# Embedding stage: the convolution of the preceding batch, whole after two tiles or in five pieces between tiles

## The chip, the core and the metric

The program runs on one NeuronCore of a Trainium2 chip. The core has five engines that run side by side and meet only at semaphores: TensorE (PE in the rows, its weight loads PEld), VectorE (DVE), ScalarE (ACT), GpSimd (POOL) and SyncE (SP). The metric is the device time of one execution in microseconds (us), the median of several executions.

## What is computed

The reference is a small language-model tower: an embedding, two attention layers and two mixture-of-experts layers, each on a normalised copy of the running sum `h`. Only the first stage matters here. It takes 16 x 1024 token numbers, gathers for each the 9 neighbouring rows of an embedding table (64 numbers each), and contracts them with a 9 x 64 x 64 weight:

```python
offsets = jnp.arange(-(KSIZE // 2), KSIZE // 2 + 1)
idx = jnp.clip(x[..., None] + offsets, 0, INP_SIZE - 1)
gathered = emb[idx]
out = jnp.einsum('btkh,ohk->bto', gathered, W) + b
```

The layers that follow (`h = h + attention(layernorm(h))` and three more of that kind) take `h` and, per row of it, the mean and the variance.

## The kernel before

All stages stand in `build`, one after the other, each in a block of its own: the next begins when every engine has left the one before. The embedding is `emit_embedding`. It loops over 16 batches of 1024 tokens, and each batch is 8 tiles of 128 tokens. A window of 9 x 64 = 576 numbers belongs to each token.

The five engines each have their own list of instructions, written out by hand, and run it strictly in that order. No scheduler reorders anything. In the order of the data:

- POOL gathers the windows of tile `t` into `win[:, t, :]` (L244), 8 gathers a batch. A gather waits until the tile's previous content has been transposed (`win_free`).
- PE turns each tile by five 128 x 128 transposes into the PSUM buffer `psT[t % 2]` (L262). I call this group T0, T1, ... T7. It waits for the gather (`landed[t]`) and for the copy that emptied the same PSUM buffer two tiles earlier (`t_read[t % 2]`).
- ACT copies the even tiles (L317) and DVE the odd ones (L365) from PSUM into `winT[par]`, one of two buffers that alternate by batch.
- PE convolves the preceding batch from the other `winT` buffer into `psC` (L273): 5 chunks of the 576 numbers, each chunk two matmuls, for the lower and upper half of the tokens, whose outputs lie in partitions 0 to 63 and 64 to 127. The last chunk uses 64 rows of the array, the others 128. The profile records two instructions for each of these matmuls, so 20 a batch.
- ACT adds the bias and copies `psC` to `cT` (`copy_conv`, L307). PE transposes this back by four transposes into `psO` (`transpose_back`, L282).
- DVE copies `psO` to `h` and makes the mean and the centred values (`take_output`, L349 to L354). ACT squares them (`square`, L312). DVE sums the squares (`measure_variance`, L360).

`body(b, par)` is one batch of an engine's list. `turns` writes batch 0, a loop of 7 turns with two batches each, and batch 15. At the end the convolution and output of batch 15 follow alone.

Of the kernel before, what the change touches and what calls it, by code (L numbers as in the profile page):

```python
# [29 lines left out]
P = 128  # L30
NB, T, D = 16, 1024, 64
TILES = T // P
# [7 lines left out]
HALF = 512  # L40
# [101 lines left out]
def batch(tensor, b):  # L142

    return tensor[:, bass.ds(b * TILES, TILES)]


def wide(ap, n):

    return ap.unsqueeze(2).to_broadcast([ap.shape[0], ap.shape[1], n])
# [25 lines left out]
def emit_embedding(nc, x, table, w, bias, h_sb, stats, ident, later):  # L175
    mean, var = stats[:, 0, :], stats[:, 1, :]
    WIN = KS * D
    CHUNKS = 5
    starts = [0, 128, 256, 384, WIN - P]
    with ExitStack() as ctx:  # L180
# [5 lines left out]
        winT = [sb(f"winT{i}", [P, CHUNKS, T]) for i in range(2)]  # L186
        w_sb = sb("conv_w", [P, CHUNKS, D])
# [4 lines left out]
        psC = ctx.enter_context(nc.psum_tensor("psC", [P, HALF], F32))  # L192
# [12 lines left out]
        conv_done = s("conv_done")  # L205
# [16 lines left out]
        @block.sync  # L222
        def _(sp):
            sp.dma_start(xi[:, :].rearrange("p (b t) -> p b t", t=TILES),
                         x.rearrange("b (p t) -> p b t", t=TILES)).then_inc(x_loaded, 16)
            sp.dma_start(w_sb[:, 0:4, :], w[0:4 * P, :].rearrange("(c p) o -> p c o", p=P)).then_inc(w_loaded.sem, 16)
            sp.dma_start(w_sb[D:P, 4, :], w[4 * P:WIN, :]).then_inc(w_loaded.sem, 16)
            for half in (slice(0, D), slice(D, P)):
                sp.dma_start(b_col[half, :], bias.unsqueeze(1)).then_inc(b_loaded.sem, 16)
            for weights in later:  # L230
                weights.start(sp)
# [19 lines left out]
        @block.tensor  # L251
        def _(pe):
            for q in (*t_read, out_read):
                q.open(pe)
            pe.wait_ge(w_loaded.sem, w_loaded.take(32))

            def transpose(b, t, first):
                pe.wait_ge(landed[t], b * 16 + 16)
                read = t_read[t % 2]
                pe.wait_ge(read.sem, read.take())  # L260
                for c in range(CHUNKS):
                    last = nc.tensor.transpose(psT[t % 2][:, c * P:(c + 1) * P],  # L262
                                               win[:, t, starts[c]:starts[c] + P], ident[:, :])
                    if c == 0 and not first:
                        last.then_inc(win_free.sem, 1)
                last.then_inc(t_done[t % 2].sem, 1)

            def convolve(par):

                for c in range(CHUNKS):  # L270
                    lo = 0 if c < CHUNKS - 1 else D
                    for half in range(2):
                        last = nc.tensor.matmul(psC[half * D:(half + 1) * D, :], w_sb[lo:P, c, :],  # L273
                                                winT[par][lo:P, c, half * HALF:(half + 1) * HALF], start=(c == 0),
                                                stop=(c == CHUNKS - 1), skip_group_check=True)
                last.then_inc(conv_done.sem, 1)

            def transpose_back():
                pe.wait_ge(cT_ready.sem, cT_ready.take())
                pe.wait_ge(out_read.sem, out_read.take())  # L280
                for j in range(TILES // 2):
                    last = nc.tensor.transpose(psO[:, j * P:(j + 1) * P], cT[:, j * P:(j + 1) * P], ident[:, :])  # L282
                last.then_inc(out_done.sem, 1)

            def body(b, par, prev=True, settle=True):
                for t in range(TILES):
                    transpose(b, t, first=(not prev and t == 0))
                    if t == 1 and prev:
                        convolve(1 - par)
                    if t == 4 and prev:  # L290
                        transpose_back()
                if settle:
                    for q in (w_loaded, *t_read, cT_ready, out_read):
                        q.settle(pe)
            turns(pe, body)
            for read in t_read:
                pe.wait_ge(read.sem, read.take())
            convolve(1)
            transpose_back()

        @block.scalar
        def _(act):
            act.wait_ge(b_loaded.sem, b_loaded.take(32))

            def copy_conv():
                act.wait_ge(conv_done.sem, conv_done.take())
                nc.scalar.activation(cT[:, :], psC[:, :], ACT.Identity, bias=b_col[:, :],  # L307
                                     scale=1.0).then_inc(cT_ready.sem, 1)

            def square():  # L310
                act.wait_ge(centred_done.sem, centred_done.take())
                nc.scalar.activation(centred[:, :, :], centred[:, :, :], ACT.Square).then_inc(squared.sem, 1)  # L312

            def body(b, par, prev=True, settle=True):
                for t in range(0, TILES, 2):
                    act.wait_ge(t_done[0].sem, t_done[0].take())
                    nc.scalar.activation(winT[par][:, :, t * P:(t + 1) * P],  # L317
                                         psT[0][:, 0:CHUNKS * P].rearrange("p (c n) -> p c n", c=CHUNKS),
                                         ACT.Copy).then_inc(t_read[0].sem, 1)
                    if t == 0 and prev:  # L320
                        copy_conv()
                if prev:
                    square()
                if settle:
                    for q in (b_loaded, t_done[0], conv_done, centred_done):
                        q.settle(act)
            turns(act, body)
            copy_conv()
            square()

        @block.vector
        def _(dve):
            dve.wait_ge(x_loaded, 16)

            nc.vector.tensor_scalar(rows[:, :], xi[:, :], float(-(KS // 2)), float(VOCAB - 1 + KS // 2),
                                    ALU.max, ALU.min).then_inc(clipped, 1)
            dve.wait_ge(clipped, 1)
            nc.vector.tensor_scalar(xi[:, :], rows[:, :], float(PAD - KS // 2), None, ALU.add).then_inc(clipped, 1)
            dve.wait_ge(clipped, 2)
            nc.vector.tensor_copy(rows[:, :], xi[:, :]).then_inc(rows_ready, 1)  # L340

            def link(ins):
                ins.then_inc(e_chain.sem, 1)
                dve.wait_ge(e_chain.sem, e_chain.take())

            def take_output(b):

                dve.wait_ge(out_done.sem, out_done.take())
                nc.vector.tensor_copy(batch(h_sb, b).rearrange("p (g j) d -> p g j d", g=2),  # L349
                                      psO[:, :].rearrange("p (j g d) -> p g j d", g=2, d=D)).then_inc(out_read.sem, 1)  # L350
                dve.drain()
                link(nc.vector.reduce_sum(batch(mean, b), batch(h_sb, b), AX.X))
                link(nc.vector.tensor_scalar(batch(mean, b), batch(mean, b), 1.0 / D, None, ALU.mult))
                nc.vector.tensor_tensor(centred[:, :, :], batch(h_sb, b), wide(batch(mean, b), D),  # L354
                                        ALU.subtract).then_inc(centred_done.sem, 1)

            def measure_variance(b):

                dve.wait_ge(squared.sem, squared.take())
                nc.vector.reduce_sum(batch(var, b), centred[:, :, :], AX.X)  # L360

            def body(b, par, prev=True, settle=True):
                for t in range(1, TILES, 2):
                    dve.wait_ge(t_done[1].sem, t_done[1].take())
                    nc.vector.tensor_copy(winT[par][:, :, t * P:(t + 1) * P],  # L365
                                          psT[1][:, 0:CHUNKS * P].rearrange("p (c n) -> p c n", c=CHUNKS)
                                          ).then_inc(t_read[1].sem, 1)
                    if t == 5 and prev:
                        take_output(b - 1)
                if prev:  # L370
                    measure_variance(b - 1)
                if settle:
                    for q in (t_done[1], out_done, e_chain, squared):
                        q.settle(dve)
            turns(dve, body)
            take_output(NB - 1)
            measure_variance(NB - 1)
# [1555 lines left out]
```

## Time and profile before

| | us |
|---|---|
| median of 3 runs | 3276.28 (3274.23 to 3278.04) |
| profiled execution, span | 3282.4 |
| PE busy | 2989.1 (91%) |
| DVE busy | 2140.1 (65%) |
| ACT busy | 2013.9 (61%) |
| POOL busy | 1099.1 (33%) |

The span runs from the first to the last recorded instruction of one profiled execution, and is the only time that the profile has of that execution. It is 6.1 us above the median of the unprofiled runs. The embedding takes roughly the first 244 us of it. The "PEclk" column is the granted clock of TensorE as a share of 2.4 GHz: 1.00 is 2.4 GHz, 0.50 is 1.2 GHz. Times in a timeline row are start and length in us, and the square bracket tells how long the engine sat idle before and what ended that. The recorded end of a matmul includes its way through the array, so two matmuls that follow closely overlap in the record.

### The profile page before, as it was taken

The numbers are of one execution on the slowest core, as the hardware profiler recorded it, in microseconds if no ns is written. First come the engines' busy times: TensorE is split into PE (matmuls) and PEld (weight loads), VectorE is DVE, ScalarE is ACT, GpSimd is POOL, SyncE is SP. The second block draws the span as 40 slices with busy tenths as digits, with TensorE's granted clock in tenths as the row PEclk, the third lists the DMA queues.
The fourth block names the chain that finished last, engine by engine and source line by source line (L and its number), as shares of the span: only waits on it lengthen the run. The fifth ranks groups of instructions, "written<-read, shape, count | busy, mean of one in ns | idle before, by whom it ended". The sixth has DMA issues, their size and how long they took to land. (4 is left out here: it accounts for less than half of the span.)

```text
span 3282.4 us, 49153 instructions
## 1 busy us (share of the span) xinstructions
PE 2989.1 (91%) x18838; PEld 1128.4 (34%) x18838; DVE 2140.1 (65%) x3042; ACT 2013.9 (61%) x2973; POOL 1099.1 (33%) x1030
## 2 busy tenths in 40 slices
PE   6876999999999999999995899999997999999475
PEld 3432333333333333333332233333332554545221
DVE  3444888888888889888887333434342455555667
ACT  2224888888888888888885355555554333343153
POOL 5533223332233222333222233333332222222266
PEclk9986999999999999999997899999998999999788
DMA  7541111111111111111110000000000000000011
GB/s 193 173 124 34 31 34 38 38 34 30 32 38 38 29 29 38 38 38 29 29 39 1 1 0 0 0 0 0 0 0 1 1 0 0 0 0 0 0 52 52
DMA packets 59959, 99.67 MB, mean 30 GB/s; under 512 B 22849, under 2 KB 24002, under 8 KB 59906
## 3 DMA queue, kind: packets, MB, share of 16 engines
q1 hardware_dynamic: 48130, 56.99, 6.9%
q0 software_dynamic: 11776, 41.97, 4.4%
q8 instruction: 33, 0.54, 0.1%
q14 instruction: 20, 0.16, 0.0%
HBM read 44.37 MB, written 4.19 MB: 15 GB/s over the span
## 5 line engine op out<-in xcount | busy, mean ns | idle before, releaser
L716 DVE TENSOR_REDUCE nmax<-ring 128x1 f32<-128x1024 f32 x1024 | 1189.1, 1210 | 121.9 <-PE ring L653 120.8
L766 ACT ACTIVATE exps<-ring,nmax 128x1024 f32<-128x1024 f32 x1024 | 1140.2, 1114 | 201.0 <-DVE nmax L716 199.6
L667 PE MATMUL outT<-exps,vz 128*32 128x256 f32 x8192 | 640.7, 391 | 1.6 <-POOL vz L797 1.1
L653 PE MATMUL ring<-k_stack,q_stack 96*128 96x512 f16 x2048 | 618.6, 387 | 20.3 <-DMA k_stack<-split_lo 12.8
L1036 ACT ACTIVATE hid<-hps,b 128x1024 f32<-128x1024 f32 x256 | 285.2, 1114 | 315.4 <-PE hps L963 315.3
L797 POOL TENSOR_TENSOR vz<-v,rz 128x128 f32<-128x128 f32 x257 | 102.5, 399 | 1037.7 <-DVE rz L723 952.8
L667 PEld LDWEIGHTS outT<-exps,vz 128*32 128x32 f32 x8192 | 168.5, 108 | 419.7 <-issue 338.0
L1429 DVE TENSOR_SCALAR a<-sps 128x1024 f32<-128x1024 f32 x128 | 156.1, 1220 | 211.6 <-PE sps L1330 210.0
L1463 ACT ACTIVATE a<-a 128x1024 f32<-128x1024 f32 x128 | 135.3, 1057 | 252.5 <-DVE a L1429 252.5
L984 PE MATMUL yps<-hid,w 128*64 128x512 f32 x1024 | 276.9, 620 | 1.5
L653 PEld LDWEIGHTS ring<-k_stack,q_stack 96*128 96x128 f16 x2048 | 120.5, 98 | 456.9 <-ACT exps L766 314.4
L1090 POOL TENSOR_TENSOR acc<-acc,term 128x512 f32<-128x512 f32 x112 | 142.1, 1269 | 404.0 <-DVE term L1217 404.0
L1341 PE MATMUL ops<-a,v 128*128 128x512 f32 x512 | 243.5, 598 | 10.7 <-ACT a L1463 10.1
L1217 DVE SCALAR_TENSOR_TENSOR term<-yps,b,wb 128x512 f32<-128x512 f32 x112 | 84.0, 750 | 196.0 <-PE yps L984 169.8
L962 PE MATMUL hps<-xs,w1h 128*128 128x512 f16 x512 | 204.8, 400 | 5.2 <-issue 5.2
L963 PE MATMUL hps<-xs,w1l 64*128 64x512 f16 x512 | 202.7, 396 | 0.0
L766 ACT ACTIVATION_READ_ACCUMULATOR exps<-ring,nmax 128x1 f32 x1024 | 197.4, 193 | 0.0
L244 POOL DMA_INDIRECT win<-in_table,idx x128 | 121.6, 950 | 90.0 <-PE psT L262 65.1
L681 PE MATMUL ring<-xT,w_qkv 64*128 64x512 f32 x256 | 131.8, 637 | 16.3 <-ACT exps L766 14.8
L962 PEld LDWEIGHTS hps<-xs,w1h 128*128 128x128 f16 x512 | 49.2, 96 | 270.7 <-issue 270.7
L262 PE MATMUL psT<-ident,win 128*128 128x128 f32 x640 | 92.1, 285 | 52.7 <-DVE winT L365 27.4
L808 POOL TENSOR_TENSOR split_lo<-split_in,split_hi 128x1024 f16<-128x1024 f32 x64 | 136.5, 2133 | 5.0
(238 smaller groups left out, 3645.2 us busy)
## 6 DMA issues: line engine op xcount, KB each, us to landing
q_stack<-split_hi SPq DMA_DIRECT2D x256, 64.0 KB, 2.0
k_stack<-split_hi SPq DMA_DIRECT2D x256, 64.0 KB, 2.0
q_stack<-split_lo SPq DMA_DIRECT2D x128, 64.0 KB, 2.0
k_stack<-split_lo SPq DMA_DIRECT2D x128, 64.0 KB, 2.0
out_h<-h SPq DMA_DIRECT2D x16, 256.0 KB
win<-in_table,idx POOLq DMA_INDIRECT x128, 3.9
w1f<-in_m_w SPq DMA_DIRECT2D x2, 512.0 KB
w<-in_m_w SPq DMA_DIRECT2D x1, 512.0 KB
```

Source lines behind the costliest of these rows:

```text
L653: last = nc.tensor.matmul(tile[:, j * HALF:(j + 1) * HALF], q_st[e.group][:, e.head, e.tile * P:(e.tile + 1) * P], k_st[e.group][:, e.head ...
L667: last = nc.tensor.matmul(outT[h * DH:(h + 1) * DH, quarter], vz[:, e.n % EG, h * DH:(h + 1) * DH], e_sb[:, e.n % EG, h, quarter], start=f ...
L716: nc.vector.tensor_reduce(nmax[:, e.head:e.head + 1], ring[e.slot][:, :], axis=AX.X, op=ALU.max, negate=True).then_inc(max_done.sem, 1)
L766: nc.scalar.activation(e_sb[:, k, e.head, :], tile[:, :], ACT.Exp, bias=nmax[:, e.head:e.head + 1], scale=1.0, accum_out=zsum[:, k, e.head ...
L808: nc.gpsimd.tensor_tensor(lo[i][:, :], split_in[i][:, :], hi[i][:, :], ALU.subtract).then_inc(split_done.sem, 1)
L962: nc.tensor.matmul(hps[ht % 2][:, cols], w1h[:, ht, :], xs[par][:, cols], start=True, stop=False)
L963: last = nc.tensor.matmul(hps[ht % 2][:, cols], w1l[0:D, ht, :], xs[par][0:D, cols], start=False, stop=True)
L984: last = nc.tensor.matmul(yps[expert % 2][half * D:(half + 1) * D, :], w2_sb[:, ht, :], hid[ht % 2][:, half * HALF:(half + 1) * HALF], sta ...
L1036: nc.scalar.activation(hid[ht % 2][:, :], hps[ht % 2][:, :], ACT.Gelu, bias=b1_sb[:, ht:ht + 1], scale=1.0 / WS).then_inc(gelu_done.sem, 1)
L1090: step(nc.gpsimd.tensor_tensor(acc[:, :], acc[:, :], term[e % 2][:, :], ALU.add))
L1341: last = nc.tensor.matmul(ops_[:, cols], v_sb[par][:, m * P:(m + 1) * P], a_sb[m % 2][:, cols], start=(m == 0), stop=(m == TILES - 1), ski ...
L1429: nc.vector.tensor_scalar(a_sb[m % 2][:, :], sps[m % 2][:, :], 0.0, S1 ** -0.5, ALU.max, ALU.mult).then_inc(relu_done.sem, 1)
```

## The change

The convolution of the preceding batch is cut into its five chunks: one is issued after each of the tiles 1 to 5. The way back (`transpose_back`) moves from after tile 4 to after tile 7. On ACT `copy_conv` moves from after the copy of tile 0 to after the copy of tile 6. On DVE `take_output` moves from after the copy of tile 5 to after that of tile 7.

```diff
-            def convolve(par):
-
-                for c in range(CHUNKS):
-                    lo = 0 if c < CHUNKS - 1 else D
-                    for half in range(2):
-                        last = nc.tensor.matmul(...)
-                last.then_inc(conv_done.sem, 1)
+            def convolve(par, c):
+
+                lo = 0 if c < CHUNKS - 1 else D
+                for half in range(2):
+                    last = nc.tensor.matmul(...)
+                if c == CHUNKS - 1:
+                    last.then_inc(conv_done.sem, 1)
...
                 for t in range(TILES):
                     transpose(b, t, first=(not prev and t == 0))
-                    if t == 1 and prev:
-                        convolve(1 - par)
-                    if t == 4 and prev:
+                    if 1 <= t <= CHUNKS and prev:
+                        convolve(1 - par, t - 1)
+                    if t == TILES - 1 and prev:
                         transpose_back()
...
-            convolve(1)
+            for c in range(CHUNKS):
+                convolve(1, c)
             transpose_back()
...
-                    if t == 0 and prev:
+                    if t == 6 and prev:
                         copy_conv()
...
-                    if t == 5 and prev:
+                    if t == TILES - 1 and prev:
                         take_output(b - 1)
```

PE, one batch of the loop, before. `psT` takes the transposes of the tiles, `psC` the convolution, `psO` the way back:

```order
L262 MATMUL psT<-ident,win 128x128 x10
L273 MATMUL psC<-winT,conv_w 64x512 x10
L262 MATMUL psT<-ident,win 128x128 x15
L282 MATMUL psO<-ident,convT 128x128 x4
L262 MATMUL psT<-ident,win 128x128 x15
```

and the same batch now:

```order
L262 MATMUL psT<-ident,win 128x128 x10
L272 MATMUL psC<-winT,conv_w 64x512 x2
L262 MATMUL psT<-ident,win 128x128 x5
L272 MATMUL psC<-winT,conv_w 64x512 x2
L262 MATMUL psT<-ident,win 128x128 x5
L272 MATMUL psC<-winT,conv_w 64x512 x2
L262 MATMUL psT<-ident,win 128x128 x5
L272 MATMUL psC<-winT,conv_w 64x512 x2
L262 MATMUL psT<-ident,win 128x128 x5
L272 MATMUL psC<-winT,conv_w 64x512 x2
L262 MATMUL psT<-ident,win 128x128 x10
L282 MATMUL psO<-ident,convT 128x128 x4
```

The ten matmuls of the convolution, one piece before, are five pairs, and the way back is the last thing of the batch.

ACT, one batch of the loop, before and then now (`winT` is the copy of an even tile, `convT` that of the convolution, `e_centred` the square):

```order
L317 ACTIVATE winT<-psT 128x5x128
L307 ACTIVATE convT<-psC,conv_b 128x512
L317 ACTIVATE winT<-psT 128x5x128 x3
L312 ACTIVATE e_centred<-e_centred 128x512
```

```order
L318 ACTIVATE winT<-psT 128x5x128 x4
L308 ACTIVATE convT<-psC,conv_b 128x512
L313 ACTIVATE e_centred<-e_centred 128x512
```

The copy of the convolution stands behind that of tile 6 now, and the square behind it, with no tile copy between them.

DVE, one batch of the loop, before and then now (`winT` is the copy of an odd tile, `h` the output, the last `stats` the sum of squares):

```order
L365 COPY winT<-psT 128x5x128 x3
L349 ISA
L349 COPY h<-psO 128x512
L352 ISA
L352 TENSOR_REDUCE stats<-h 128x8
L353 TENSOR_SCALAR stats<-stats 128x8
L354 TENSOR_TENSOR e_centred<-h,stats 128x512
L365 COPY winT<-psT 128x5x128
L360 ISA
L360 TENSOR_REDUCE stats<-e_centred 128x8
```

```order
L366 COPY winT<-psT 128x5x128 x4
L350 ISA
L350 COPY h<-psO 128x512
L353 ISA
L353 TENSOR_REDUCE stats<-h 128x8
L354 TENSOR_SCALAR stats<-stats 128x8
L355 TENSOR_TENSOR e_centred<-h,stats 128x512
L361 ISA
L361 TENSOR_REDUCE stats<-e_centred 128x8
```

All four tile copies come ahead of the output now, and between output and sum of squares stands nothing.

## Rows read from the trace of the kernel before

**Rows 1.** Windows: start and end, length, busy us (instructions) per engine, PEclk, DMA share, GB/s.

```profile
20.00:243.80 223.80, 179.94 (x1009) 99.15 (x1009) 95.92 (x143) 63.86 (x96) 114.95 (x133) 0.93 0.57 167
243.80:3282.40 3038.60, 2805.18 (x17814) 1026.49 (x17814) 2042.66 (x2895) 1948.08 (x2876) 973.64 (x880) 0.95 0.08 20
```

**Rows 2.** Timeline of one batch: the end of its convolution, then the tiles, all engines.

```profile
111.58 0.14 PEld L273 LDWEIGHTS psC<-winT,conv_w 128*64 128x64 f32 x2 [0.28 <-issue]
112.01 0.14 PEld L273 LDWEIGHTS psC<-winT,conv_w 128*64 128x64 f32 x2 [0.28 <-issue]
112.96 0.20 PEld L273 LDWEIGHTS psC<-winT,conv_w 64*64 64x64 f32 x4 [0.81 <-issue]
113.97 1.31 PE L262 MATMUL psT<-ident,win 128*128 128x128 f32 x10
...
114.77 0.70 ACT L317 ACTIVATE winT<-psT 128x640 f32<-128x640 f32 x1
...
115.62 0.74 PE L262 MATMUL psT<-ident,win 128*128 128x128 f32 x5 [0.34 <-ACT winT L317]
116.20 0.60 PE L282 MATMUL psO<-ident,convT 128*128 128x128 f32 x4
...
116.63 1.35 PE L262 MATMUL psT<-ident,win 128*128 128x128 f32 x10
...
118.12 0.68 DVE L349 COPY h<-psO 128x512 f32 x1
118.35 1.28 PE L262 MATMUL psT<-ident,win 128*128 128x128 f32 x10 [0.37 <-DVE winT L365]
...
119.91 0.69 DVE L354 TENSOR_TENSOR e_centred<-h,stats 128x512 f32 x1
120.52 0.81 DVE L365 COPY winT<-psT 128x640 f32<-128x640 f32 x1
120.63 0.63 ACT L312 ACTIVATE e_centred<-e_centred 128x512 f32<-128x512 f32 x1 [1.91 <-DVE e_centred L354]
121.17 0.69 ACT L317 ACTIVATE winT<-psT 128x640 f32<-128x640 f32 x1
121.48 0.74 PE L262 MATMUL psT<-ident,win 128*128 128x128 f32 x5 [1.85 <-DVE winT L365]
```

**Rows 3.** Timeline: PE's convolutions of this and two neighbouring batches.

```profile
109.38 4.66 PE L273 MATMUL psC<-winT,conv_w 128*64 128x512 f32 x20
122.15 6.36 PE L273 MATMUL psC<-winT,conv_w 128*64 128x512 f32 x20
136.62 4.66 PE L273 MATMUL psC<-winT,conv_w 128*64 128x512 f32 x20
```

**Rows 4.** Windows as rows 1: 4.59 us from the start of a convolution.

```profile
40.42:45.01 4.59, 4.59 (x15) 1.44 (x16) 0.82 (x1) 0.00 (x0) 2.03 (x3) 0.63 0.76 236
109.38:113.97 4.59, 4.59 (x21) 1.25 (x21) 0.82 (x1) 0.00 (x0) 2.04 (x3) 1.00 0.73 228
231.91:236.50 4.59, 4.59 (x14) 1.74 (x16) 0.50 (x1) 0.00 (x0) 0.00 (x0) 0.63 0.00 0
```

**Rows 5.** Windows as rows 1: before and in two stretches at half clock.

```profile
95.55:98.96 3.41, 3.41 (x12) 0.98 (x8) 0.29 (x1) 0.00 (x0) 1.39 (x3) 0.50 0.80 238
119.45:122.86 3.41, 1.56 (x11) 0.87 (x11) 3.10 (x6) 1.22 (x2) 2.67 (x3) 1.00 0.74 238
122.86:126.27 3.41, 3.41 (x10) 0.97 (x8) 0.22 (x1) 0.00 (x0) 1.32 (x3) 0.50 0.78 223
```

**Rows 6.** Timeline of the end of the stage.

```profile
238.31 0.69 ACT L307 ACTIVATE convT<-psC,conv_b 128x512 f32<-128x512 f32 x1 [6.62 <-PE psC L273]
239.06 0.66 PE L282 MATMUL psO<-ident,convT 128*128 128x128 f32 x4 [0.79 <-ACT convT L307]
239.75 0.69 DVE L349 COPY h<-psO 128x512 f32<-128x512 f32 x1 [7.34 <-PE psO L282]
```

**Rows 7.** The gathers (L244, POOL), 27 to 229 us: issue to landing.

```profile
DMA to landing us min/median/max: 3.6/3.9/7.5
```

More of the change, by code:

```diff
@@ L266, in transpose @@
                 last.then_inc(t_done[t % 2].sem, 1)
-            def convolve(par):
-                for c in range(CHUNKS):
-                    lo = 0 if c < CHUNKS - 1 else D
-                    for half in range(2):
-                        last = nc.tensor.matmul(psC[half * D:(half + 1) * D, :], w_sb[lo:P, c, :],
-                                                winT[par][lo:P, c, half * HALF:(half + 1) * HALF], start=(c == 0),
-                                                stop=(c == CHUNKS - 1), skip_group_check=True)
-                last.then_inc(conv_done.sem, 1)
+            def convolve(par, c):
+                lo = 0 if c < CHUNKS - 1 else D
+                for half in range(2):
+                    last = nc.tensor.matmul(psC[half * D:(half + 1) * D, :], w_sb[lo:P, c, :],
+                                            winT[par][lo:P, c, half * HALF:(half + 1) * HALF], start=(c == 0),
+                                            stop=(c == CHUNKS - 1), skip_group_check=True)
+                if c == CHUNKS - 1:
+                    last.then_inc(conv_done.sem, 1)
             def transpose_back():
```

## Prediction

> **What bounds the kernel now.** I first split the span by stage [rows 1]. The embedding is 244 of 3282.4 us, and the diff touches nothing behind it, so all that can move lies in the stretch from 20 to 243.8 us. PE is busy 179.94 of those 223.80 us, more than any other engine (POOL 114.95, DVE 95.92, ACT 63.86). Then I read one batch as a timeline, to see which waits of PE are left [rows 2, 3].
>
> From one convolution's start to the next it is 122.15 - 109.38 = 12.77 us. PE waits three times in it: 0.34 us ahead of T4 for ACT's copy, 0.37 us ahead of T7 for DVE's copy, and 1.85 us ahead of the next T1. The last is the one to understand: DVE's copy of T7 started only at 120.52, because `take_output` (118.12 to 120.60) stood ahead of it. So PE is dense but for 2.6 us a batch, and the largest wait comes from the order on DVE.
>
> The second thing is the clock. The next interval is 136.62 - 122.15 = 14.47 us: the convolution that starts at 122.15 took 6.36 instead of 4.66 us [rows 3]. From 122.86 on it ran at 1.2 GHz, and in the stretch before PE had been busy 1.56 of 3.41 us [rows 5]. I asked for such a window at each of the 16 convolutions; 9 of them have a mean clock below 1.00 (first and last of these stand in [rows 4], with one undisturbed). Each costs 1.7 us, because a convolution has no slack: 9 x 1.7 = 15.3 us of the stage are clock.
>
> **The change part by part.** The work stays: 40 transposes, 20 convolution instructions, 4 transposes back. What changes is what PE waits for, and how often the array changes its shape.
>
> *Step sizes.* The four transposes back start at 116.20 and T5 at 116.63, so a transpose takes 0.43 / 4 = 0.108 us of PE's time and a tile 0.54. The two halves of a convolution chunk go side by side, as pairs, two pairs a chunk. Loads of consecutive pairs lie 112.01 - 111.58 = 0.43 us apart, so a chunk takes 0.86 and ten pairs 4.30. From the start of the undisturbed convolution to T2 it is 113.97 - 109.38 = 4.59, so 0.29 is something else; and T1 should end its five steps at 121.48 + 0.03 (restart) + 0.54 = 122.05 where the convolution starts at 122.15, 0.10 more. These 0.39 us belong to three changes of shape: 128 x 128 to 128 x 64, to 64 x 64 for the last chunk, and back to 128 x 128. That is 0.13 each. One of them can be seen by itself: the load of the 64 x 64 form waits until 112.96, 0.95 us after the load before it, where two pairs need 0.86.
>
> *Switches.* Before, a batch has 3. Now it has 10, into and out of each of five chunks. The direct change from 128 x 64 back to 128 x 128 isn't in the trace; its bounds are nothing and twice what its neighbours cost. I take 0.14 for every switch, since the three shown agree.
>
> The page "TensorEngine Tiling (Array Packing)" of the Trainium skill, section "Key Properties", speaks against this edit: going to another tiling mode empties the array first. By that rule each chunk between two tiles pays twice, and the rows agree, at 0.13 us a switch. Without a drain the added switches would be free, which is the case of one rival below.
>
> *Waits that go.* A chunk of 0.86 us and a tile between two uses of a PSUM buffer give each copy 1.4 us or more. ACT's copy needs 0.70 and 0.15 to hand back (it ends at 115.47, T4 starts at 115.62), DVE's 0.81 and the same, so the waits at T4 and T7 go. T1's goes too, since DVE now copies T7 before `take_output`.
>
> *Waits that come.* The output becomes a chain that begins at T6 and must end before the next batch's T2. PE's way back needs `copy_conv`, which stands behind ACT's copy of T6. DVE's `take_output` needs the way back. ACT's square needs `take_output`, and behind the square on ACT is queued the copy of the next T0, for which T2 waits. From T6's start to T2's start: tile to ACT's copy 0.80 (113.97 to 114.77), copy 0.70, `copy_conv` 0.69, hand-over 0.06 and way back to DVE 0.69 (239.00, 239.06, 239.75 [rows 6]), `take_output` 2.48 (118.12 to 120.60 [rows 2]), square and T0's copy 1.26 (to 121.86), hand-over 0.15. Sum 6.83 us.
>
> In that time PE has T6, T7, the way back, T0, T1 and chunk 0: 4 x 0.54 + 0.47 + 0.86 + 0.2 for switch and restarts = 3.7. So it waits 3.1 us: 1.2 at the way back (0.80 + 0.70 + 0.69 + 0.06 less the 1.08 of T6 and T7) and 1.9 at T2. That is more than the 2.6 us which go. Queued behind T2 are the chunks 1 to 4, and nothing else waits for them until the next T6. DVE's sum of squares and its copy of T1 end some 7.5 us after T6's start, ahead of T3.
>
> *The new period.* From T2 to T6 PE is dense: 4 x 0.54 + 4 x 0.86 + 8 switches x 0.14 = 2.16 + 3.44 + 1.12 = 6.72. With the chain, 6.83 + 6.72 = 13.55, say 13.6, against 12.77: +0.8 us a batch at full clock.
>
> *Sum at full clock.* 13 full intervals, from batch 2 to batch 15: 13 x 0.8 = +10.4. Batch 1 has no output ahead of it, so its T2 doesn't wait: 13.6 - 1.9 = 11.7 against 12.77, or -1.1. At the end the way from the last T1 to the last convolution is 0.64 (T1 and a switch) + 0.86 (chunk 0) + 2.0 to T2, 6.7 to T6 and 2.8 to the convolution (0.80 + 0.70 + 0.69 + 0.06 + 0.5) = 13.0 against 12.8: +0.2. Sum +9.5 us.
>
> *Clock.* The 9 falls lose their old places. Before, waits of 0.37 and 1.85 us stood 1.3 us apart ahead of the convolution [rows 2]. Now 1.2 and 1.9 us stand 2.6 us apart, spread further though larger in sum. The bounds are no fall and one in each of 15 batches. I take three, nearer to none: even before, 7 of 16 convolutions went undisturbed with the waits closer together, and a fall lengthens its batch, which moves the next wait. At 1.6 each, part of it over a wait, 4.8. The clock's balance is -15.3 + 4.8 = -10.5.
>
> *Edits at nothing.* Gathers: they land 3.9 us after their issue [rows 7], POOL is busy half of the stage, and a tile is needed again 12 us after it is freed. Uncovered, the slowest landing (7.5) would cost 7.5 - 3.9 = 3.6 us once, in the first batches. PE's counting at the loop's end now lies behind the way back, and so ahead of T0 and inside the 1.9 us that T2 waits.
>
> Total: +9.5 - 10.5 = -1.0 us on the span of 3282.4, so 3281.4, and as a difference on the median 3275.3. I say 3275.5. Its own range, two falls more or fewer (3.2) and 0.03 us a switch either way (0.03 x 7 x 15 = 3.2), is 3269 to 3282.
>
> **The rivals.**
> - *The clock falls at least as often as before.* The wait at T2 recurs each 13.6 us, and falls of before recur at 27.3 (122.86 - 95.55 [rows 5]), twice that: once wait and fall meet, they may meet in each batch, and what follows T2 is dense. For it: the waits are larger in sum. Against: a fall moves the next wait. From 9 falls on it decides: 3276.3 + 9.5 - 15.3 + 14.4 = 3284.9; with 15 it is 3294.5. Slower.
> - *Switches cost double* where a chunk of full height goes straight back to transposes, four times a batch: 4 x 0.14 x 15 = 8.4, so 3283.9. Against: the three shown agree.
> - *The added switches are free.* 7 x 0.14 x 15 = -14.7; a shorter dense part lets the clock fall oftener, say 6 times, +4.8: 3265.6. Against: the change from T1 to the convolution keeps 128 rows and shows 0.10.
> - *No fall at all*: 3276.3 + 9.5 - 15.3 = 3270.5.
> - *The change doesn't bring the chain*: waits go and none come. Then a batch is 8 x 0.54 + 0.47 + 4.30 + 10 x 0.14 = 10.5 us, and with no falls 3276.3 - 14 x 2.3 - 15.3 = 3229. It needs ACT's copy of T0 not to stand behind the square, but it does.
>
> **How the numbers follow.** The forecast has 0.60, the clock as often as before 0.17, double switches 0.07, free switches 0.07, no fall 0.08, no chain 0.01. What a measurement of this kernel can tell from no change is about 0.2%, 6.5 us, so 3269.7 to 3282.8. Inside lie 0.56 of the forecast, 0.04 of no fall and 0.02 of the first rival: 0.62. Faster: 0.02 + 0.04 + 0.07 + 0.01 = 0.14. Slower: 0.02 + 0.15 + 0.07 = 0.24. The range that leaves out 2 in 10 is 3266 to 3287.
>
> **What would show it.** Right: ten restarts of 0.10 to 0.15 us around the five pieces; in a batch one wait of about 1.2 us at the way back, ended by ACT, and one of about 1.9 us at T2, ended by ACT's tile copy; 13.6 us from T1 to T1 where the clock stays; about three falls; the stage's end at 240 to 246 us. Wrong: a wait at T3 to T7, waits for gathers, T2 not waiting, or more than six falls. If the span moves by more than the stage's end does, the cause lies outside of all this.

## The result and the profile after

| | changed | before | ratio, 95% interval |
|---|---|---|---|
| first timing, 20 runs each | 3285.22 (3272.53 to 3290.43) | 3276.25 (3268.44 to 3283.81) | 1.0021 (1.0011 to 1.0031) |
| second timing, 12 and 23 runs | 3280.22 (3273.97 to 3290.98) | 3280.14 (3272.87 to 3285.43) | 1.0007 (0.9996 to 1.0019) |

In the first timing the changed kernel is 0.21% slower (0.11 to 0.31%, or 3.6 to 10.2 us), clear of no change. The second timing says 0.07%, which its interval can't tell from nothing. (The ratio is worked out otherwise than from the two medians, and differs from theirs a little.) The time lies inside the range of the prediction (3266 to 3287), but the forecast of no change missed. Single executions of either kernel spread over 15 to 20 us, several times the effect. That spread turns out to be half of the story.

Here is one batch in the profiled execution of the changed kernel, from the convolution's fourth chunk to the next batch's T2, as timeline rows (POOL, weight loads and some rows of DVE and ACT left out). The first three rows come earlier: T6 and T7 of the batch ahead, then T0 and T1, and T2 of this batch:

```profile
105.62 1.31 PE L262 MATMUL psT<-ident,win 128*128 128x128 f32 x10
108.96 1.28 PE L262 MATMUL psT<-ident,win 128*128 128x128 f32 x10 [0.55 <-issue]
112.64 0.74 PE L262 MATMUL psT<-ident,win 128*128 128x128 f32 x5 [1.38 <-ACT winT L318]
...
116.71 1.08 PE L272 MATMUL psC<-winT,conv_w 128*64 128x512 f32 x4
117.72 0.76 PE L262 MATMUL psT<-ident,win 128*128 128x128 f32 x5
118.42 1.07 PE L272 MATMUL psC<-winT,conv_w 64*64 64x512 f32 x4
119.42 1.31 PE L262 MATMUL psT<-ident,win 128*128 128x128 f32 x10
120.22 0.70 ACT L318 ACTIVATE winT<-psT 128x640 f32<-128x640 f32 x1 [2.70 <-PE psT L262]
120.83 0.68 ACT L308 ACTIVATE convT<-psC,conv_b 128x512 f32<-128x512 f32 x1
121.56 0.66 PE L282 MATMUL psO<-ident,convT 128*128 128x128 f32 x4 [0.83 <-ACT convT L308]
122.39 0.69 DVE L350 COPY h<-psO 128x512 f32 x1 [0.79 <-PE psO L282]
123.24 1.08 PE L272 MATMUL psC<-winT,conv_w 128*64 128x512 f32 x4
123.98 0.24 DVE L354 TENSOR_SCALAR stats<-stats  x1
124.98 0.63 ACT L313 ACTIVATE e_centred<-e_centred 128x512 f32<-128x512 f32 x1 [3.47 <-DVE e_centred L355]
125.52 0.69 ACT L318 ACTIVATE winT<-psT 128x640 f32<-128x640 f32 x1
126.35 0.74 PE L262 MATMUL psT<-ident,win 128*128 128x128 f32 x5 [2.03 <-ACT winT L318]
```

Read the PE rows from 116.71 on first. A chunk and the tile behind it alternate: 116.71, 117.72, 118.42, 119.42. A chunk takes 1.01 us where its two pairs need 0.86, and a tile with a chunk behind it 0.70 where five transposes need 0.54. Each switch costs 0.15 us. Then follow the chain: T6 and T7 start at 119.42, ACT copies tile 6, then the convolution, PE does the way back at 121.56 (it waited), DVE makes the output, ACT squares it, and only then copies the T0 of the next batch (125.52), for which T2 waits 2.03 us. In every second batch (112.64) that wait is 1.38 us, because PE starts T0 later there: it sits idle for 0.55 us at the loop's end (108.96), for nothing that the profile shows. All waits of [rows 2] (0.34 at T4, 0.37 at T7, 1.85 at T1) are gone.

From 30 to 230 us PE's waits sum to this, changed kernel first and before second (who waits, for whom: us in total, times, longest):

```profile
PE psT L262 <- ACT winT L318: 23.9, 14, 2.0
PE psO L282 <- ACT convT L308: 11.6, 14, 0.8
PE psT L262 <- issue: 3.7, 7, 0.6
```

```profile
PE psT L262 <- DVE winT L365: 26.8, 29, 1.9
PE psT L262 <- ACT winT L317: 5.1, 15, 0.3
PE psT L262 <- issue: 3.3, 7, 0.6
```

The wait for DVE has become a wait for ACT, and the sum has grown from 35 to 39 us.

The stage as a window from the first T1 of batch 1 to its last instruction, then the rest of the program. The changed kernel, columns as in rows 1:

```profile
28.10:242.07 213.97, 169.17 (x979) 86.44 (x979) 97.00 (x140) 60.13 (x92) 112.33 (x128) 1.00 0.59 165
242.07:3285.06 3042.99, 2807.34 (x17814) 1024.61 (x17814) 2043.00 (x2896) 1948.93 (x2876) 973.92 (x880) 0.95 0.08 20
```

and the same of the execution of before on which the prediction rests:

```profile
26.98:243.53 216.55, 174.44 (x979) 94.73 (x979) 93.45 (x140) 61.63 (x92) 110.43 (x128) 0.93 0.55 163
243.53:3282.42 3038.89, 2805.18 (x17814) 1026.49 (x17814) 2042.66 (x2895) 1948.08 (x2876) 973.64 (x880) 0.95 0.08 20
```

In this pair the stage got 2.6 us shorter, not longer. The two stretches did not run at the same clock: PEclk is 0.93 before and 1.00 after. So the question for the runs: how much of the 9 stretches at 1.2 GHz that I had counted belongs to the kernel, and how much to that one execution?

### The profile page after: what moved, and what is told of

It reads as the page before. It is cut to its first block and busy times, and to the rows that moved or that the text cites. A ratio compares the mean times of both kernels' runs of the same rounds, so it can differ in the third digit from the quotient of the medians.

```text
span 3285.1 us, 49153 instructions
## 1 busy us (share of the span) xinstructions
PE 2986.6 (91%) x18838; PEld 1118.6 (34%) x18838; DVE 2144.0 (65%) x3042; ACT 2013.2 (61%) x2973; POOL 1101.4 (34%) x1030
## 5 line engine op out<-in xcount | busy, mean ns | idle before, releaser
L244 POOL DMA_INDIRECT win<-in_table,idx x128 | 122.0, 953 | 87.4 <-PE psT L262 66.1
L1307 POOL TENSOR_TENSOR a_ql<-a_q,a_qh 128x1024 f16<-128x1024 f32 x16 | 42.1, 2628 | 281.8 <-DVE a_qh L1439 281.8
```

## The experiments

**Both kernels again, unchanged.** The edit is none. What was expected of the kernel before:

> The kernel before, once more, unchanged. Theory A (the sample): the profiled execution of before, 3282.4 us, was slower than its median because TensorE's clock fell 9 times in its embedding stage, which is more than usual; then another profile shows fewer falls there (3 to 6), the stage ends near 235 to 239 us instead of 243.5, and the span lies near 3274. Theory B (behind the stage): the embedding always has about 9 falls and ends at 243 us; what made the changed kernel slower lies in the later stages. Then this profile shows 8 to 10 falls before 240 us and the stage's end at 242 to 245 us again, and the span differs from 3282 only in later stages.

and of a third profile of it:

> The kernel before, unchanged, a third profile. Theory A: the number of falls before 240 us is again a different one (9 and 4 so far), between 0 and 10, and the stage's end is 229.5 us plus 1.6 for each, within 1.5 us. Rival: the end of the stage doesn't follow the number of falls.

Measured, the same window in the two new profiles of before:

```profile
28.50:236.29 207.79, 165.62 (x979) 93.14 (x979) 93.50 (x140) 61.35 (x92) 109.91 (x127) 0.97 0.58 169
236.29:3268.74 3032.45, 2797.64 (x17814) 1023.73 (x17814) 2042.91 (x2895) 1948.16 (x2876) 973.61 (x880) 0.95 0.08 20
```

```profile
28.10:239.58 211.48, 169.35 (x979) 93.45 (x979) 93.47 (x140) 61.69 (x92) 110.31 (x128) 0.95 0.57 166
```

The window takes 216.55, 207.79 and 211.48 us at a mean clock of 0.93, 0.97 and 0.95, with 9, 4 and 6 stretches at 1.2 GHz in it. Take 1.7 off for each: 201.3, 201.0 and 201.3. The stage has one length at full clock, and the number of falls varies by execution. Theory A holds for the sample, though the span of the second profile, 3268.7, lies 5 us below what was expected. Against the kernel before of the same timing, this repeat of it has a ratio of 0.9998 (0.9985 to 1.0011). The rest of the program varies too, 3032.45 to 3038.89, in code that is the same.

Of the changed kernel was expected:

> The changed kernel, once more, unchanged. Theory A: its stage shows no or few falls again and ends at 241 to 244 us, since its period of 13.76 us a batch is set by the output chain and not by the clock; the ratio to before is 1.001 to 1.003. Theory B: the stage ends at 242 us and the time from there to the end is 3 to 5 us longer than in the kernel before, in each profile.

> The changed kernel, unchanged, a third profile. Theory: again no fall of the clock before 240 us, 213.9 us from the first T1 of batch 1 to the stage's end, as in two profiles so far, whatever the span. Rival: falls come in some executions here too, and the two profiles without were luck; then one or more fall before 240 us.

```profile
27.40:241.22 213.82, 169.04 (x979) 86.37 (x979) 97.05 (x140) 59.95 (x92) 111.82 (x128) 1.00 0.58 165
241.22:3276.63 3035.41, 2801.05 (x17814) 1023.79 (x17814) 2042.97 (x2895) 1948.26 (x2876) 973.73 (x880) 0.95 0.08 20
```

```profile
27.30:244.16 216.86, 172.20 (x979) 87.54 (x979) 96.98 (x140) 59.92 (x92) 112.11 (x128) 0.98 0.58 162
```

The ratio was to be 1.001 to 1.003 and is 1.0007 (0.9996 to 1.0019). The three profiles have 0, 0 and 2 falls in the stage; the third missed the expectation of none. Its 3.0 us over the others are the two falls at 1.5 each. So the stage takes 213.9 us at full clock, against 201.2: **12.7 us more**, and the clock gives part of it back: on the average of three profiles each, 6.3 falls of 1.7 (10.8 us) before, 0.7 (1.0 us) after. By them the stage comes to +2.9 us. Theory B fell: the time behind the stage was 3043.0, 3035.4 and 3033.2 in the changed kernel and 3038.9, 3032.5 and 3038.2 in the one before, with no constant difference.

Three profiles are a small sample of falls, but the mean granted clock is on record for more executions: all 33 of the changed kernel, and 64 of the kernel before (those of the later timings). Spans in us, grouped by that clock:

| mean clock | changed: mean span (executions) | before: mean span (executions) | difference |
|---|---|---|---|
| 0.952 | 3288.7 (3) | 3278.1 (16) | 10.6 |
| 0.953 | 3286.6 (4) | 3273.7 (5) | 12.9 |
| 0.954 | 3283.7 (8) | 3271.5 (18) | 12.3 |
| 0.955 | 3278.9 (8) | 3269.0 (5) | 9.8 |
| all | 3280.6 (33) | 3275.3 (64) | 5.3 |

At the same clock the changed kernel is 10 to 13 us longer, and over all executions 5.3 us: the rest is clock. Its mean is 0.9547 against 0.9528 before. The clock rows of all twelve profiles have only the two levels 1.2 and 2.4 GHz; with these, the means are 297.1 against 309.5 us at 1.2 GHz per execution, 12.5 us less (standard error 2.4). In dense PE work such a stretch costs half its length (a fall of 3.41 us cost 1.7), so the clock gives back some 6.2 us. As an estimate, with the difference put down to the embedding, since the code behind it is the same: +12.7 - 6.2 = +6.5 us, give or take 2.5. That is 3.7 falls fewer, where the two sets of three profiles had differed by 5.7. The executions come from several timings, and the medians of the kernel before differ between these by up to 6 us (3273.7 to 3280.1); the 2.5 leaves that out.

**The idle time ahead of T1 filled.** This asks whether the falls come from that wait, and what they are worth in the median.

```diff
                     transpose(b, t, first=(not prev and t == 0))
+                    if t == 0 and prev:
+                        for j in range(12):
+                            nc.tensor.transpose(psD[:, (j % 4) * P:(j % 4 + 1) * P], ident[:, :], ident[:, :])
```

> The kernel before plus twelve transposes of the identity into an unused PSUM bank, behind T0 of each batch from batch 1 on, in the wait that PE has ahead of T1; their result is read by nobody. They are 12 x 0.109 = 1.3 us of PE work inside a wait of 1.85. Theory A (half-clock stretches in the embedding are part of the normal time of the kernel before, and they come from the idle time ahead of T1): no fall before 240 us, each interval from T1 to T1 12.8 us, the stage ends at 228 to 230 us, and the median falls by the mean number of falls of before, 4 to 6, times 1.7: 7 to 10 us, ratio 0.997 to 0.998. Rival (falls are not tied to that wait): as many falls as before and a ratio of 1.000.

Measured: 3268.48 us, ratio 0.9977 (0.9962 to 0.9991), which is the ratio expected. One batch in the timeline, PE:

```profile
119.47 4.66 PE L274 MATMUL psC<-winT,conv_w 128*64 128x512 f32 x20
...
128.44 0.74 PE L263 MATMUL psT<-ident,win 128*128 128x128 f32 x5 [0.37 <-DVE winT L369]
129.69 0.74 PE L263 MATMUL psT<-ident,win 128*128 128x128 f32 x5 [0.52 <-issue]
130.27 1.47 PE L291 MATMUL psD<-ident 128*128 128x128 f32 x12
131.58 0.73 PE L263 MATMUL psT<-ident,win 128*128 128x128 f32 x5
132.24 4.66 PE L274 MATMUL psC<-winT,conv_w 128*64 128x512 f32 x20
```

and two windows around the only fall that was left, columns as in rows 1:

```profile
218.00:222.20 4.20, 1.90 (x12) 0.92 (x13) 3.21 (x6) 0.84 (x2) 0.00 (x0) 1.00 0.00 0
222.20:225.60 3.40, 3.40 (x11) 1.16 (x8) 0.00 (x0) 0.00 (x0) 0.00 (x0) 0.50 0.00 0
```

The dummies stand where the wait was, T1 starts no later (from one convolution to the next it is still 12.77 us), and no convolution in the loop ran at 1.2 GHz in this execution. No fall at all in the stage had been expected. The one fall came at 222.20, behind the stage's last wait, which has no filling. The window from T1 takes 203.1 us: 201.4 and that fall. At full clock it is as long as before (201.2), so the gain is the falls alone. The kernel issues 180 more of some 18,800 matmul instructions and is 0.23% faster. That is also an independent measure of the falls in before: 0.0023 x 3276 = 7.5 us (2.9 to 12.4), or 4 to 5 more than here (2 to 7). The rival is out.

**Only the late chain.** The kernel before, its convolution whole after T1, with the three moves to the end of the batch.

```diff
-                    if t == 4 and prev:
+                    if t == TILES - 1 and prev:
                         transpose_back()
...
-                    if t == 0 and prev:
+                    if t == 6 and prev:
                         copy_conv()
...
-                    if t == 5 and prev:
+                    if t == TILES - 1 and prev:
                         take_output(b - 1)
```

> The kernel before with only the late output chain of the change: way back after tile 7, copy_conv after ACT's copy of tile 6, take_output after DVE's copy of tile 7; the convolution stays whole after tile 1. Theory A, by the durations of the traces: no chunk is switched in and out (saves 7 x 0.14 = 1.0 us a batch against the changed kernel), and T2 stands behind the whole convolution, 4.6 us after T1, so the chain's end is covered; one wait of 0.8 us at the way back. Period 12.1 us at full clock, stage's end near 218 us plus 1.7 for each fall of the clock; with 4 falls 225, total ratio 0.995. Rival (the late chain itself is what costs): the period stays above 13.4 us and the ratio is 1.000 or more.

Measured: 3258.55 us, ratio 0.9941 (0.9926 to 0.9957). PE in one batch:

```profile
134.29 0.65 PE L282 MATMUL psO<-ident,convT 128*128 128x128 f32 x4 [0.58 <-ACT convT L307]
134.78 1.25 PE L262 MATMUL psT<-ident,win 128*128 128x128 f32 x10
135.97 4.66 PE L273 MATMUL psC<-winT,conv_w 128*64 128x512 f32 x20
140.56 1.31 PE L262 MATMUL psT<-ident,win 128*128 128x128 f32 x10
```

T2 and T3 start at 140.56 with no wait: the whole convolution covers the chain's tail. The window from T1 takes 189.4 us with no fall, 12.0 us a batch, as expected (12.1). So the late chain by itself is a gain of 12 us at full clock, because it moves `take_output` out of the way of T7's copy. I had expected about four falls and there was none. What makes the change slower is the chain together with the pieces.

**The changed kernel with the square one batch later.** The convolution stays in five pieces. The square goes behind ACT's copy of the next T0, and its sum behind DVE's copy of T1. To keep the count right, batch 1 and the last two are written out, and the loop has six turns. The excerpt leaves that out.

```diff
                                          ACT.Copy).then_inc(t_read[0].sem, 1)
+                    if t == 0 and prev and lag:
+                        square()
                     if t == 6 and prev:
                         copy_conv()
-                if prev:
-                    square()
...
+                    if t == 1 and prev and lag:
+                        measure_variance(b - 2)
                     if t == TILES - 1 and prev:
                         take_output(b - 1)
-                if prev:
-                    measure_variance(b - 1)
```

> The changed kernel, but the square of an output is issued on ACT one batch later, behind the copy of tile 0, and its sum on DVE one batch later, behind the copy of tile 1 (batches 0 and 1 and the last two are written out for it). The convolution stays in five pieces. Theory A: the wait of 2.0 us at T2 goes, the wait at the way back (about 1.1 us) and the switches stay: period 12.1 to 12.3 us instead of 13.76 at full clock, stage's end near 219 us plus 1.7 for each fall, total ratio 0.994 to 0.997 against before. Rival (the switches are what costs, the waits would be paid elsewhere): period above 13 us and a ratio of 1.000 or more.

Measured: 3257.24 us, ratio 0.9938 (0.9923 to 0.9953), a little better than the 0.994 to 0.997 expected. Timeline, PE:

```profile
122.06 0.66 PE L284 MATMUL psO<-ident,convT 128*128 128x128 f32 x4 [0.83 <-ACT convT L310]
122.56 1.26 PE L264 MATMUL psT<-ident,win 128*128 128x128 f32 x10
123.74 1.08 PE L274 MATMUL psC<-winT,conv_w 128*64 128x512 f32 x4
124.75 0.76 PE L264 MATMUL psT<-ident,win 128*128 128x128 f32 x5
```

The wait at the way back is the same 0.83 us, and T2 at 124.75 stands 1.01 us behind the chunk, with no wait. 12.0 us a batch, 189.4 us for the window. The 1.75 us a batch between this and the changed kernel (13.76) are the exposed tail of the chain. The edit moves two instructions, the square on ACT and its sum on DVE. The wait at T2 was for ACT's copy of T0, so it is the square ahead of that copy that carries it; the two were not moved one at a time.

**Two pieces instead of five.**

```diff
-                    if 1 <= t <= CHUNKS and prev:
-                        convolve(1 - par, t - 1)
+                    if t in (1, 3) and prev:
+                        for c in ((0, 1, 2) if t == 1 else (3, 4)):
+                            convolve(1 - par, c)
```

> The changed kernel with the convolution in two pieces instead of five: chunks 0 to 2 after tile 1, chunks 3 and 4 after tile 3. The output chain stays as late as in the change, and so is its length from T6 to the next T2, 6.9 us. Theory: what the five pieces cost is that only one chunk (0.86 us) lies between T1 and T2, so that the chain is exposed there, and the switches. With three chunks ahead of T2 the wait there shrinks from 2.0 to about 0.4 us, and from T2 to T6 PE has two chunks and three switches instead of four and eight: period 12.2 to 12.7 us instead of 13.76, stage's end 218 to 224 us, ratio 0.995 to 0.997. Rival (any interleaving exposes the chain in full): period 13.5 us or more and a ratio of 1.000 or more.

Measured: 3261.40 us, ratio 0.9951 (0.9933 to 0.9969). T2 of one batch:

```profile
140.15 2.80 PE L272 MATMUL psC<-winT,conv_w 128*64 128x512 f32 x12
143.43 0.74 PE L262 MATMUL psT<-ident,win 128*128 128x128 f32 x5 [0.48 <-ACT winT L319]
```

The wait at T2 is 0.48 us in this batch; in the one ahead of it T2 did not wait. The window takes 194.98 us, 12.4 a batch, in the middle of what was expected. How much of the chain's tail is covered depends on how much PE work stands between T1 and T2: 0.86 us leaves 1.4 to 2.0 open, 2.6 leaves at most 0.5, 4.3 leaves nothing.

**One move alone.** The large wait of before was T7's copy behind `take_output`. This moves only that.

```diff
-                    if t == 5 and prev:
+                    if t == TILES - 1 and prev:
                         take_output(b - 1)
```

> The kernel before with one move alone: take_output on DVE after the copy of tile 7 instead of tile 5. Convolution, way back and copy_conv stay early. Theory: T7's copy is no longer late, so the wait at T1 shrinks from 1.85 to at most 0.6 us, and the output still ends well ahead of the next batch's need, since the way back is done after T4. Period 11.3 to 11.7 us, the stage ends at 208 to 214 us, ratio 0.991 to 0.993. Rival (the output on DVE then delays the next batch's T1 copy, as in the changed kernel): period 12.5 us or more, ratio above 0.995.

Measured: 3242.45 us, ratio 0.9898 (0.9881 to 0.9915). PE in one batch:

```profile
120.86 4.66 PE L273 MATMUL psC<-winT,conv_w 128*64 128x512 f32 x20
...
131.58 0.74 PE L262 MATMUL psT<-ident,win 128*128 128x128 f32 x5 [0.46 <-DVE winT L365]
132.25 4.66 PE L273 MATMUL psC<-winT,conv_w 128*64 128x512 f32 x20
```

The wait at T1 is 0.46 us where it was 1.85. And with the way back one tile later (`if t == 4` to `if t == 5`):

> As out7, and the way back after tile 5 instead of tile 4, which gives PE a tile to do while the PSUM copy is under way. Theory: the wait ahead of T7 shrinks by 0.3 us: period 11.0 to 11.4 us, the stage ends at 203 to 210 us, ratio 0.989 to 0.992, if the gathers keep up (8 x 1.25 + 0.5 = 10.5 us of POOL a batch). Rival (the gathers bound it): PE waits for landings and the period is not below that of out7.

Measured: 3243.86 us, ratio 0.9896 (0.9879 to 0.9914). The windows, out7 first:

```profile
28.90:209.90 181.00, 158.16 (x979) 90.89 (x979) 95.78 (x140) 61.37 (x92) 113.40 (x127) 1.00 0.67 194
209.90:3253.94 3044.04, 2810.01 (x17814) 1025.15 (x17814) 2042.53 (x2896) 1948.14 (x2876) 973.81 (x880) 0.95 0.08 20
```

```profile
27.40:203.66 176.26, 159.91 (x979) 90.83 (x979) 94.09 (x140) 61.55 (x92) 110.52 (x128) 1.00 0.69 200
```

Both have the expected period (11.4 and 11.1 us) and beat both kernels by 1%. For out7 that is more than the 0.7 to 0.9% expected: at full clock its window is 20 us shorter than before (181.0 against 201.2), and in its profile the clock did not fall in it. The second edit takes 4.7 us more out of the stage, but the medians don't show it: the rest of the program spreads by more than that.

## Why the prediction was wrong, step by step

- *What changes on PE.* Right. The waits at T4, T7 and T1 went; one at the way back and one at T2 came, both ended by ACT. Idle time in the records is 0.83 and 2.03 us (1.38 in every second batch); from the last transpose's slot it is 1.0 and 2.1, where 1.2 and 1.9 were said.
- *Switches.* Right: 0.14 said, 0.15 measured (1.01 - 0.86, 0.70 - 0.54), also for the direct change from 128 x 64 back to 128 x 128 that before did not show. The rule of the Trainium skill's page "TensorEngine Tiling (Array Packing)", section "Key Properties", on the drain at a change of tiling mode, agrees with the trace, at that price. The rivals with double and with free switches fell.
- *The period.* **Missed, too small.** 13.55 was worked out and rounded to 13.6; from T2 to T2 it is 13.71 in the batch shown, and 13.76 on average. The dense part was 6.78 (said 6.72), the chain 6.93 (said 6.83). The terms that were too small lie on DVE: 0.83 from the way back's start to the copy of `h`, where the end of the stage had 0.69, and 2.59 from there to the square, said 2.48 (the scaling of the mean alone took 0.24 where it had taken 0.17). One was too large: from ACT's copy of T6 to that of the convolution it is 0.61, said 0.70. The 0.69 came from [rows 6], where that copy stands behind the loop; inside the loop an ISA instruction stands ahead of it on DVE, which may be the difference, but no run shows it. The 13 full intervals took 179.3 us (from T1 at 40.0 to T1 at 219.3), +13.3 over 13 x 12.77, not +10.4.
- *Sum at full clock.* +9.5 said, +12.7 measured: too small by 3.2 us, 2.9 of them from the period.
- *The clock of before.* **Missed, too large.** The 15.3 us of falls were read from one execution and then taken off the median of others. Its span was 6.1 us over that median; as a span is 1.7 to 2.0 us shorter than the time of the same execution, that execution lay about 8 us over it. Three profiles have 9, 4 and 6 falls. The mean, 6.3, is 10.8 us; the filled kernel gives 7.5 and its own fall of 1.7, about 9. So the term was 4.5 us or more too large. The sign was there to be read: an execution well over the median has more of something than usual, and in this stage the only thing that varied much from batch to batch was the clock.
- *The clock after.* Three falls said (4.8 us), 0, 0 and 2 seen (1.0 us). The rival with as many falls as before fell. The balance of the two clock terms was said to be -10.5. It is -9.8 by three profiles each, where the two misses nearly cancel by chance, and some -6.2 by the clocks of 33 and 64 executions, 4.3 less.
- *The total.* -1.0 said. By the three profiles each it is +12.7 - 9.8 = +2.9 us, by the clocks of all executions +6.5. The timings say +6.9 (3.6 to 10.2) and +2.3 (-1.3 to 6.2). So the prediction failed in two terms of its sum: the loss at full clock was 3.2 us too small, and the gain by the clock, taken from one long execution, some 4 us too large. What was right is how the waits move and what a switch costs. How far between +2.9 and +6.9 the true difference lies is open.

## What to carry to other kernels

When work is moved behind other work, follow the whole chain that hangs on it to the instruction that stands last in some engine's queue. Here the piece that interleaving spread out was also the cover under which the chain's tail had run; the same late chain with the convolution whole was 0.6% faster. The wait that the change aimed at was one instruction in the wrong place on DVE, and moving it alone was worth 1%. Before a profile's clock goes into a sum, compare its execution with the median, and look at a second profile: the work at full clock was the same in every execution of a kernel, the number of falls was not, and only its mean could be compared.

## What the runs showed of the hardware

- The number of falls to 1.2 GHz in the same stage of the same program was 9, 4 and 6, and the time behind the stage spread from 3031.9 to 3044.0 us over all profiles, whose program is the same there. Over 64 executions of the kernel before, the span goes with the mean clock: 3283.9 us at 0.949 (2 executions), 3278.1 at 0.952 (16), 3263.6 at 0.957 (1).
- A little useless work can pay: 12 transposes in a wait of 1.85 us left one fall in the profile, behind another wait, and took 0.23% off the time.
- In three executions of the kernel before there were 19 falls: 15 at or just ahead of the convolution that follows waits of 0.37 and 1.85 us with 1.3 us of work between them, 3 in the other batches, where a wait of 1.06 to 1.17 us stands ahead of it, and one behind the stage's last wait of 2.30 us. Idle stretches of 1.0 and 2.1 us with 2.6 us of work between them brought 2 falls in three executions of the changed kernel. So the sum of idle time alone doesn't order them; that the spacing does is argued, not tested by itself.
- A switch between transposes (128 x 128) and convolution pairs (128 x 64 or 64 x 64) costs 0.15 us in each direction, whichever forms meet.
